# Reordering one stretch of VectorE work, moving a row-information fetch, and waiting once per score table

## The diff under test

Three edits are made together. On VectorE, the maxima over the last piece of tile 4 come ahead of the two normalizations of tiles 0 to 3 (`add_normed`, `norm_again`), and the second of these comes behind `average(T - 1)`. On ScalarE's queue, `row_info` is fetched at block 20 of e0 and block 12 of e1 instead of block 3, and what it reads is written at block 3 instead of block 1. On SyncE, the tables of tiles 0 to 3 are each read after one wait for all scatters of the tile, instead of one wait for each of the five pieces; the four pieces of tile 4 that do not depend on the last scatters keep a wait each.

```diff
@@ -80,7 +80,7 @@
 
 BASES = {"before": 0, "rest": EC + 1, "one_of": 0, "cell": BUCKETS * P, "tile": BUCKETS * P + P, "order": BUCKETS * P + P + 3}
 BASES["ends"] = BASES["order"] + BUCKETS
-ENDS = list(range(1, BUCKETS))
+ENDS = [T * m for m in range(1, T)] + [T * (T - 1) + s for s in range(1, T)]
 BASE_SIZES = (2 * (EC + 1), BASES["ends"] + len(ENDS))
 LATE = [(0, (T - 1) * P, tuple(range(T - 1))), ((T - 1) * P, P, (T - 1,))]
 
@@ -1585,11 +1585,11 @@
             add_elu(2)
             last_maxima(0)
             add_elu(3)
-            add_normed(0, 1, 2, 3)
-            norm_again(0, 1, 2, 3)
             merge_piece(T - 1)
             last_maxima(1)
+            add_normed(0, 1, 2, 3)
             average(T - 1)
+            norm_again(0, 1, 2, 3)
             add_elu(T - 1)
             add_normed(T - 1)
             norm_again(T - 1)
@@ -2181,7 +2181,7 @@
                 def step(b, q):
                     s = q % 2
                     static = isinstance(b, int)
-                    if static and b == 3:
+                    if static and b == 4 + (nblk - 8) // 4 * 4:
                         fetch_info()
                     if not (static and b + 1 >= nblk):
                         copy_turned(b + 1, 1 - s)
@@ -2197,7 +2197,7 @@
                         ins.then_inc(sem(name + "_silu"), 1)
                     if not (static and (b == 0 or b - 1 >= nblk - KEPT[name])):
                         store(b - 1, 1 - s)
-                    if static and b == 1:
+                    if static and b == 3:
                         act.wait_ge(sem(name + "_routed"), 4)
                         act.dma_start(slot_rows[0].rearrange("(p c) -> p c", p=P),
                                       slotf[:, :, :].rearrange("p j t -> p (j t)"))\
@@ -2402,7 +2402,6 @@
             def load_table(m):
 
                 for s in range(T):
-                    await_scatters(m * T + s)
                     load_piece(m, s)
 
             def load_piece(m, s):
@@ -2414,15 +2413,19 @@
 
             sp.wait_ge(sem("sorting"), SORTING["ends"])
             sp.wait_ge(sem("h2"), 1)
+            await_scatters(0)
             load_table(0)
             sp.wait_ge(sem("h2"), 2)
+            await_scatters(1)
             load_table(1)
             sp.wait_ge(sem("h2"), 3)
+            await_scatters(2)
             load_table(2)
+            await_scatters(3)
             load_table(3)
             sp.wait_ge(sem("merged"), 3)
             for s in range(T - 1):
-                await_scatters(T * (T - 1) + s)
+                await_scatters(T - 1 + s)
                 load_piece(T - 1, s)
             sp.wait_ge(sem(f"sdense{T - 1}"), (T - 1) * 2 * 16 * len(PARTS))
             for w in range(2):
```

## The computation

```python
xn = layernorm(x)
x = x + gatv2(xn, edges) + mixer(xn)          # 4 heads, softmax over the edges of each destination
x = x + moe16(layernorm(x))                   # 16 experts, hidden 512, top 2
xn = layernorm(x)
x = x + gated_graph_attention(xn, edges) + linear_attention(xn)
x = x + attention_and_moe8(layernorm(x))      # causal attention, then 8 experts, hidden 682, top 2
```

## The kernel as it stood

| | |
|---|---|
| median of 3 runs | 1042.29 us (1037.74 to 1042.86) |
| time of the profiled execution | 1042.29 us |
| its span in the profile | 1040.5 us |
| mean granted TensorE clock | 0.891 of full speed |
| busy TensorE, VectorE | 845.8 us (81%), 778.3 us (75%) |
| busy ScalarE, GpSimd | 353.5 us (34%), 391.5 us (38%) |
| chain that ended last | TensorE 58%, VectorE 25%, issue 7%, DMA 5%, GpSimd 2%, ScalarE 2% |

### Profiler output for the unedited kernel

The page is one execution under the profiler, slowest core; times in us unless marked ns, Lnnn a source line. Parts: engine busy times, 40 slices in busy tenths (PEclk is TensorE's granted clock), DMA queues, the critical chain, the costliest instruction groups (busy, mean ns, idle before and its releaser), DMA issues.

```text
span 1040.5 us, 18459 instructions
## 1 busy us (share of the span) xinstructions
PE 845.8 (81%) x5485; PEld 738.1 (71%) x5485; DVE 778.3 (75%) x2013; ACT 353.5 (34%) x1004; POOL 391.5 (38%) x321
## 2 busy tenths in 40 slices
PE   4899876899599986934499999958994894999996
PEld 2578766788488874833489998745882783988885
DVE  7778888778866588995778888677887648666635
ACT  0277554445365356622111111012630351211110
POOL 3279477767567656760222223300000001221105
PEclk9998997969699998866599999968996896899999
DMA  8750000000321462410489999800000003898773
GB/s 278 247 180 2 2 3 3 3 3 3 58 44 12 89 157 41 67 17 18 146 310 337 316 326 315 268 25 0 2 1 1 0 2 95 294 366 297 280 261 101
DMA packets 44440, 129.37 MB, mean 124 GB/s; under 512 B 14045, under 2 KB 28339, under 8 KB 37323
## 3 DMA queue, kind: packets, MB, share of 16 engines
q1 hardware_dynamic: 27902, 112.64, 33.2%
q0 software_dynamic: 10464, 8.67, 4.7%
q10 hardware_dynamic: 5992, 7.04, 1.9%
HBM read 108.83 MB, written 19.26 MB: 123 GB/s over the span
## 4 chain that ended last, share of the span: by engine, by line
PE 58%; DVE 25%; issue 7%; DMA 5%; POOL 2%; ACT 2%; DVEq 0%; POOLq 0%; SPq 0%; ACTq 0%
PE bank L880 13%; PE bank L668 7%; PE bank L891 6%; PE bank L600 4%; PE bank L813 4%; PE bank L802 3%; DVE tc L1302 2%; POOL arena L2348 2%; PE bank L646 2%; DMA arena<-slot_y,sloti 2%; DVE cnt L1296 2%; DVE arena L1308 2%; PE bank L978 2%; DMA arena<-in_exp 2%; PE bank L686 2%
## 5 line engine op out<-in xcount | busy, mean ns | idle before, releaser
L2314 POOL DMA_INDIRECT pair_scores<-arena,pair_cells x184 | 241.7, 1313 | 117.5 <-issue 55.7
L2338 POOL DMA_INDIRECT arena<-row_tab,ids x42 | 57.7, 1375 | 430.8 <-DVE ids L1724 423.9
L880 PE MATMUL bank<-arena 128*128 128x128 f32 x1480 | 180.0, 280 | 2.7 <-DMA arena<-in_exp 2.5
L880 PEld LDWEIGHTS bank<-arena 128*128 128x128 f32 x1480 | 174.4, 196 | 4.6 <-DMA arena<-in_exp 2.8
L668 PE MATMUL bank<-x_hi,hot 125*125 x368 | 119.6, 350 | 7.1 <-issue 1.5
L2071 ACT ACTIVATE tc<-bank 125x256 f32<-125x256 f32 x184 | 70.6, 384 | 135.5 <-PE bank L668 128.7
L668 PE MATMUL bank<-x_lo,hot 125*125 x368 | 106.0, 307 | 0.0
L891 PE MATMUL bank<-arena 128*128 128x256 f32 (+1 forms) x404 | 97.6, 384 | 0.6 <-DMA arena<-in_exp0o 0.6
L668 PEld LDWEIGHTS bank<-x_hi,hot 125*125 125x125 f32 x368 | 76.5, 208 | 21.5 <-issue 18.8
L1302 DVE TENSOR_TENSOR tc<-tc,vec 125x512 f32<-125x512 f32 x92 | 63.5, 691 | 34.1 <-ACT tc L2072 33.4
L891 PEld LDWEIGHTS bank<-arena 128*128 128x128 f32 (+1 forms) x404 | 72.1, 190 | 14.4 <-issue 6.0
(11 more groups left out here) (410 smaller groups left out, 1692.6 us busy)
## 6 DMA issues: line engine op xcount, KB each, us to landing
arena<-in_exp SPq DMA_DIRECT2D x25, 1024.0 KB, 6.6
arena<-in_exp SPq DMA_DIRECT2D x17, 1386.0 KB, 6.1
arena<-in_exp0o SPq DMA_DIRECT2D x25, 512.0 KB, 6.3
pair_scores<-cnt SPq DMA_DIRECT2D x10, 1093.8 KB
arena<-in_exp1o SPq DMA_DIRECT2D x17, 640.0 KB
arena<-pair_scores SPq DMA_DIRECT2D x25, 218.8 KB
slot_y<-arena ACTq DMA_DIRECT2D x34, 128.0 KB, 6.1
fmaps<-pair_scores SPq DMA_DIRECT2D x15, 218.8 KB
```

Of the source, the lines that this page charges most:

```text
L880: mm = pe.matmul(banks[1 + 2 * q + buf][0:rows, i * SLOTS:(i + 1) * SLOTS], w_in(s, q, k, m, rows), xsT[:, s, k, :], start=(k == 0), stop= ...
L2314: p.indirect_dma_start(out=pair_scores[which], in_=sc_ring[:, i, which, :], in_offset=None, out_offset=bass.IndirectOffsetOnAxis(ap=pair_c ...
L2338: p.indirect_dma_start(out=xs[:, q, :], out_offset=None, in_=tab, in_offset=bass.IndirectOffsetOnAxis(ap=ids[:, q, :], axis=0))\
```

## On the chip

Slower: a run takes 0.99% more time than it did.

The changed kernel takes 1048.20 us (median of 6 runs, 1047.95 to 1052.33) against 1040.68 us for the kernel before in the same comparison (6 runs, 1037.74 to 1042.86): a ratio of 1.0099, with a 95% interval of 1.0070 to 1.0127. It is slower by about 1%; the quotient of the two medians alone is 1.0072, near the lower end of that interval.

What follows compares the result with a forecast made beforehand. The prediction hung the first edit's stretch on the score table's last piece. It summed +2.5 - 0.9 = +1.6 us, less about 1 us for a high base, to about 1043 us, no change, 8 in 10 between 1037 and 1047.

Steps and rivals of the forecast that it cites:

- allowance of 1 us for a high base: Base kernel's time: its median sits at the top of its runs, so about 1 us comes off the sum.
- VectorE's order: End of scoring, tile 4: the second normalization enters the path to the router; 4.1 - 1.4 = about 2.7 us more, less a few tenths.
- a few tenths for a ScalarE wait: Path to the router: the added normalization covers a ScalarE wait, taking a few tenths of a us off 2.7 us.
- the 1.4 us given back: Last piece of tile 4: VectorE, idle until it lands near 470.7, does the last maxima about 1.4 us earlier.
- The early fetch's stall: Block 3 of e0: the row_info fetch delays weights; TensorE's waits of 0.83 and 1.52 us, 2.35 us together, go.
- The late fetch: Block 20 of e0: beside dense weight loads VectorE waits, the last row gather slips, about 1.5 us is given back.
- net gain of 0.9 us: First expert layer, e0: the 2.35 us stall goes, about 1.5 us is given back, so it gains about 0.9 us.
- In the second expert layer the fetch is in nobody's way: e1: the row_info fetch is in nobody's way before or after the change.
- The single waits cost nothing: Score tables 0 to 3: one wait per table costs nothing, as VectorE reaches them long after their reads.

## Looking back

### Why the prediction was wrong

I forecast 1043 us and no change. The kernel takes 1048.2 us, 1.0% more than before by the ratio of the comparison (0.7% by its two medians), outside the range of 1037 to 1047. The main cause is that each of the three edits lengthens the kernel and none repays it: alone on the kernel before, VectorE's new order costs 0.43% (0.17 to 0.69), the single waits for the score tables 0.31% (0.02 to 0.60), and the later fetch 0.23% (-0.08 to 0.54), where the traces, not the time, show that it is a loss. Their sum, 0.97%, lies inside the interval of the whole, 0.70 to 1.27%; that it comes within 0.02% of the whole's 0.99% is luck, given the width of the intervals. In microseconds the prediction had +2.5, 0 and -0.9 for the three, and they measured about +4.5, +3.2 and +2.4. Its allowance of 1 us for a high base held: the kernel before took 1040.68 us in the comparison, against 1042.29 us in the three runs known at the time.

- **VectorE's order: right in mechanism, too small.** The prediction put the second normalization, 4.1 us, into the path to the router, gave back 1.4 us for earlier maxima over the last piece and a few tenths for a ScalarE wait, and so had about +2.5 us. The mis-sized term is the 1.4 us given back. In the two traces only 0.62 us came back, because the piece was taken up at 471.46 us and not at the estimated 470.7, and the finish of tile 4 came 3.33 us later (489.10 against 485.77 us). And the trace before had the earliest piece of all eleven (read at 466.65 us): in six of the eight traces with the old order, two of them among the four that also keep the old pace of the reads, VectorE had ended both normalizations and waited for the piece (0.29 to 5.48 us), so there was nothing to give back. That fits the 4.5 us (1.8 to 7.2) that the new order alone cost in time.
- **The early fetch's stall: nearly right.** The prediction took back the 2.35 us that TensorE waited for weights at blocks 4 and 5 of the first expert layer, beside the early fetch. From block 0 to block 20 that layer became 1.8 us shorter on the mean of the traces. But the kernel with only the fetch moved still waited 1.80 us at block 4, so the stall was not the fetch's alone; DMA is busy 94% of the time from block 0 to block 20.
- **The late fetch: a step that had the wrong size.** The prediction let VectorE wait for the fetched data and gave back 1.5 us for that. VectorE waited 7.15 us, because the slower half of the fetch took 12.4 us to land beside the weight loads, and behind that wait stood the node numbers of block 24, the layer's last. Their row gather went out at 652.05 us, after 15.42 us of GpSimd's idling, and TensorE waited 4.98 us for its rows. The stretch from block 20 to the next layer's first transposes grew by 4.5 us. With the first use of the fetched data moved one block later, behind those node numbers, it grew by 2.1 us in the one trace of that kernel; there the gather of the stored rows waited 9.78 us for a row store that ScalarE had issued behind the fetch. The net gain of 0.9 us that was forecast for this layer became a loss of 2.4 us in time and 2.7 us in the traces.
- **In the second expert layer the fetch is in nobody's way: right, as far as the traces show.** From that layer's row store to the first store of the output it is 163.4 to 164.3 us with the late fetch and 161.6 to 164.9 us with the early one.
- **The single waits cost nothing: wrong.** The prediction asked only whether VectorE would have to wait for tables 0 to 3. It does not. But the reads are under way together with GpSimd's scatters, each of which waits for an earlier one to land, and the last piece of tile 4 can be read only after the last scatter. In the kernel before, the scatters wait for landings 6.4 us in all over 26 scatters from 290 to 336 us, where no table is read, and 6.2 us over 5 scatters from 336 to 349 us, where table 1 is read. Without the waits between pieces, table 1's 20 reads go out in 8.4 instead of 11.6 us, and on the mean of the traces the last piece is read 3.2 us later. With the same edit for tables 0 to 2 but the wait repeated before each piece, so that the reads kept their old pace, the kernel took 1.0000 of the time before (0.9977 to 1.0024), against 1.0031, 1.0032 and 1.0032 for three kernels with quick reads. This supports the pace as the cause; the intervals overlap, so it is not proved. How quicker reads would delay the scatters was not isolated, nor was table 2 run alone. The Trainium skill, "DMA: Bandwidth & Descriptors", section "Queues, rings and completion order", says that a DMA engine takes turns between its queues at whole packets. The trace agrees in so far as scatters land later while a table is read, in the numbers above; it shows no packet's turn.

By the same section of the Trainium skill's "DMA: Bandwidth & Descriptors", a fetch issued by ScalarE and weight loads issued by SyncE take such turns too. That agrees with the trace of the changed kernel for the fetch: its halves landed after 8.4 and 12.4 us in the first expert layer, where DMA was 97% busy ahead of it (600 to 634 us), and after 6.7 and 8.8 us in the second, where it was 79% busy (950 to 985 us).

### What to carry to other kernels

Before moving a transfer closer to its use, ask what stands behind the wait in the program order of the engine that uses it, and take the transfer's length from the busiest stretch. A semaphore wait that looks superfluous may be pacing a queue that other, slower transfers need: look at who shares the DMA engines, not only at who waits for the data. And one trace of a kernel whose runs spread by 1% can lack the very loss that the timed medians show; time each edit alone, and compare several traces by stage.

### What the hardware showed

GpSimd's own time for one scatter doubles in places with the same work. In the kernel before it is 1.19 us at 409.96 us, then 2.43, 2.14 and 2.13 us from 411.45 us on, where VectorE merges tables and takes maxima over 2500 and 625 elements; the mean over all 184 scatters is 1.31 us.

```profile
409.96 1.19 POOL L2314 DMA_INDIRECT pair_scores<-arena,pair_cells  x1 [0.44 <-issue]
411.45 2.43 POOL L2314 DMA_INDIRECT pair_scores<-arena,pair_cells  x1 [0.30 <-issue]
414.19 2.14 POOL L2314 DMA_INDIRECT pair_scores<-arena,pair_cells  x1 [0.30 <-issue]
416.64 2.13 POOL L2314 DMA_INDIRECT pair_scores<-arena,pair_cells  x1 [0.30 <-issue]
```

From 411.45 us to the last one at 463.03 us the scatters go out 2.3 us apart on average in that trace, so each scatter that lags when scoring ends (21 to 25 are left at 411.5 us in the traces) puts off the last piece by about 2 us. The cause of the doubling was not tried, and VectorE's long instructions alone do not settle it: the 1.19 us scatter at 409.96 us already ran beside a merge of 2500 elements, which VectorE began at 410.06 us.
